# A graph layer on one core: gathered rows pre-multiplied and summed onto x, keys and values beside the first gathers, the feed-forward front beside the later ones

### What is the reference?

```python
xn = _layernorm(x)
# graph part
gathered = edge_val[:, None] * xn[edge_col]
e1 = segment_sum(gathered, edge_row, N)
gnn = (xn - e1 * (learnable_diag + 1.0)) @ weight + bias
# mixing part: linear attention, keys and values normalised over their 64 lanes
q, k, v = split(xn @ Wqkv.T)                   # to heads
k, v = inst_norm(k), inst_norm(v)
mix = (q @ (k.T @ v) / N) @ Wout.T + bout
x = x + gnn + mix
# feed-forward part: slice attention
y = _layernorm(x)
slice_weights = softmax(((y @ W_x + b_x) @ W_slice + b_slice) / temp)
slice_norm = slice_weights.sum(nodes)
slice_token = (slice_weights.T @ (y @ W_fx + b_fx)) / (slice_norm + 1e-5)
attn = softmax((slice_token @ W_q) @ (slice_token @ W_k).T * SCALE)
x = x + ((attn @ (slice_token @ W_v)).T spread by slice_weights) @ W_out + b_out
```

### Which lines change?

The sort stage no longer computes keys and values. It computes for each two blocks the normalised rows, their transposes, and the rows times the graph weight already scaled by -(diag + 1), and stores these products; the gather takes them. x is loaded once and stays resident, and the gathered sums are added onto it, so that the gather's blocks need neither a transpose of the sums nor a product with the graph weight nor a second load of x. Step masks and the normalisation move from VectorE to ScalarE; small weights are folded within the sort. The indices are made chunk by chunk, and gathers begin after the first chunk. In the gather, the first 40 rounds run keys and values (5 blocks per 2 rounds), the last 58 rounds the feed-forward front (5 blocks per 3 rounds) with statistics taken for 5 blocks at once.

```diff
...
-        xn_d = nc.dram_tensor("xn_table", (NPAD, D), F32).ap()
+        y_d = nc.dram_tensor("message_rows", (NPAD, D), F32).ap()
...
+                for k in range(XA // NXB):
+                    load_x(sp, k * NXB, NXB).then_inc(a_x, 16)
...
             @block.tensor
...
-                for slot, step in ((3.5, transpose_xn), (4.5, keys), (5.5, values), (9.7, dots)):
-                    steps += both(slot, step)
+                steps += [(7.2, transpose_xn), (9.8, y_rows)]
                 pipeline(pe, steps)
...
+                def y_rows(q, par):
+                    pe.wait_ge(b_xnt, q + 1)
+                    pe.wait_ge(b_wm2, 1)
+                    later(pe, b_yc, q)
+                    for k in range(2):
+                        for c in range(KC):
+                            last = nc.tensor.matmul(py[:, k * D:(k + 1) * D], xnt[:, k, c * P:(c + 1) * P], wm2[:, c, :],
+                                                    start=(c == 0), stop=(c == KC - 1))
+                    last.then_inc(b_y, 1)
...
             @block.vector
...
-                steps += [(2 * WID + 2 * s + 1.2, steps_of(s)) for s in range(NS)]
                 steps += [(3 * WID + 0.3, records), (2 * WID + 11, summed), (2 * WID + 12, positions)]
-                for slot, step in ((0.4, stats), (0.7, mean_var), (1.2, var_eps), (2.2, inverse), (2.4, masked_rstd),
-                                   (2.7, shift), (3.1, normalise), (6.7, square_sums), (7.1, variances),
-                                   (7.4, products), (8.4, inverse_kv), (8.7, scaled_values)):
-                    steps += both(slot, step)
+                steps += [(0.8, stats(0)), (2.7, stats(1)), (3.2, mean_var(0)), (3.3, mean_var(1)), (4.7, inverse),
+                          (5.1, shift)]
                 pipeline(dve, steps)
...
+                pipeline(act, [(3.9, root), (5.5, fold_out), (6.0, normalise(0)), (6.5, normalise(1)), (8.5, xn_t), (11.0, y_out)]
+                         + [(2 * WID + 0.7 + 2 * s, steps_of(s)) for s in range(NS)])
...
+        KP, FP = 2, 3
+        NK = 5
+        KR = 20 * KP
+        NM = -(-NBLK // NK)
+        KW, FW, XW = KP * RT / NK, FP * RT / NK, 3
...
+        def phases(engine, gather, key_steps, between, block_steps, end_steps):
+            stage(engine, gather, key_steps, KP, 0, KW, KP)
+            between()
             flag = engine.value_load(apart[0:1, 0:1], min_val=0, max_val=1)
+            rest = NBLK - KR
+            hold = (rest - FP * (NM - 1)) * RT
             with engine.If(flag == 0):
+                stage(engine, gather, block_steps, FP, KR, FW, rest - FP * (NM - 1), hold=hold)
...
+                with pool.Fori(1, NBLK + 1) as turn:
+                    for u in range(RT):
                         pool.wait_ge(c_apart, 1)
                         for k, (q0, _) in enumerate(HALF):
                             if u == q0:
                                 pool.wait_ge(c_idx[k], turn)
                         pool.wait_ge(c_xfree[u], turn)
-                        pool.indirect_dma_start(out=X[:, u, :], out_offset=None, in_=xn_d,
+                        pool.indirect_dma_start(out=X[:, u, :], out_offset=None, in_=y_d,
...
+                def keys(t, k, m):
+                    pe.wait_ge(c_xt[k], 16 * (m + 1))
+                    later(pe, k_k, t)
+                    keys_values(k, 0).then_inc(k_keys, 1)
+
+                def values(t, k, m):
+                    later(pe, k_vs, t)
+                    keys_values(k, 1).then_inc(k_vals, 1)
...
+                        nc.tensor.matmul(px, ones3[:, :], b1_3[:, :], start=True, stop=False)
+                        pe.wait_ge(c_xt[k], 16 * (m + 1 + uses(k)))
+                        for c in range(KC):
+                            nc.tensor.matmul(px, xt[:, k, c * P:(c + 1) * P], wx1[:, c, :], start=False, stop=False)
+                        nc.tensor.matmul(px, ident[:, :], row_of(t), start=False, stop=True).then_inc(d_mm, 1)
...
+                rest = [(21.4, transpose_y), (23.4, logits), (24.4, logits_rest), (32.4, slice_sums),
+                        (33.4, slice_sums_rest), (36.3, transpose_weights)]
+                phases(pe, [(u, tile(u)) for u in range(RT)], [(0.3, keys), (1.6, values), (7.7, dots)], mixing,
+                       [((0.5, XW), x1(lambda m, k: NBLK * RT if isinstance(m, int) and m == NM - 1 else
+                                             m * (FP * RT) + (KR * RT + k * XW - 2)))] + rest,
+                       [((0.5, XW), x1(lambda m, k: NBLK * RT))] + rest)
...
+                steps = [((3.2, XW), stats), ((3.9, XW), mean_var), ((18.5, 0), inverse), ((19.2, 0), shift),
+                         (20.2, normalise), (25.9, maxima), (26.3, minus_maxima), (30.6, inverses), (31.4, slice_weights),
+                         (39.6, add_norms)]
+                phases(dve, [(-0.5, blocks(0, mid)), (mid - 0.5, blocks(mid, RT))] + [(u, add(u)) for u in range(RT)],
+                       [(4.2, square_sums), (5.4, inverse_kv), (6.0, products), (6.7, scaled_values)], mixing, steps, steps)
...
```

More of the change, by code:

```diff
@@ L580, in pipeline @@
                 round_(q, q % 2, lambda late: 0 <= q - late < NQ)
[L582 to L588, removed]
         with nc.Block() as block:
@@ L606, in store_transposed @@
[L606 to L615, removed]
@@ L624, in _ @@
+                load_x(sp, XA, NXL).then_inc(b_xl, 16)
+                with sp.Fori(0, NQ) as q:
+                    stores(q)
+                sp.wait_ge(b_xst, 16 * NQ)
+                sp.wait_ge(b_yst, 16 * NQ)
+                sp.wait_ge(b_w, NBW * 16)
             @block.gpsimd
             def _(pool):
+                link = Chain(pool, b_plchain)
+                pool.wait_ge(b_w, NBW * 16)
+                link(pool.tensor_tensor(row1, row1, row1b, ALU.add))
+                for parts3, r in ((b1_3, row1), (b2_3, row2)):
+                    split_rows(link, pool, parts3[:, :], r, ident, r1[:, 1, 0:D], r1[:, 1, D:2 * D], r1[:, 2, 0:D])
@@ L661, in xn_t @@
[L661 to L675, removed]
@@ L783, in _, with transpose_xn @@
-                steps = [(15.7, rank_start), (2 * WID + 0.9, clear_perm), (2 * WID + 8.9, destinations)]
+                def transpose_xn(q, par):
+                    pe.wait_ge(b_xn, 2 * q + 2)
+                    later(pe, b_xnt, q)
+                    for k in range(2):
+                        for c in range(KC):
+                            last = nc.tensor.transpose(ptr[:, k * D + c * P:k * D + (c + 1) * P],
+                                                       xnb[:, k, c * P:(c + 1) * P], ident[:, :])
+                    last.then_inc(b_tr, 1)
@@ new lines, in mean_var, with step, inverse @@
+                def mean_var(k):
+                    def step(q, par):
+                        dve.wait_ge(b_stat, 4 * q + 2)
+                        nc.vector.sem_inc(passed, 1)
+                        nc.vector.bn_aggr(mv[:, k, :], st6[:, k, :]).then_inc(b_stat, 1)
+                    return step
+                def inverse(q, par):
+                    dve.wait_ge(b_sd, q + 1)
+                    later(dve, b_xn, 2 * q)
+                    nc.vector.reciprocal(rstd[:, :], sd[:, :]).then_inc(b_rstd, 1)
@@ L1215, in gps_layer @@
         e_st = sem("e_st")
-        def rounds(engine, gather, block_steps, first=0, at_end=None):
-            def part(steps, k):
-                return [(slot - k * RT, f) for slot, f in steps if k * RT <= slot < (k + 1) * RT]
-            s0, s1, s2 = [part(block_steps, k) for k in range(3)]
-            end0 = part(at_end or block_steps, 0)
-            def run(*parts):
-                steps = [(slot, f, t) for part, t in parts for slot, f in part]
-                for _, f, t in sorted(steps, key=lambda s: s[0]):
-                    f(t)
-            with engine.Fori(first, first + LAG) as i:
-                run((gather, i))
+        TLG = ((0, 1), (1, 4), (4, 9), (9, NCH))
@@ new lines, in group_of, with in_order @@
+        def group_of(c):
+            return next(k for k, (a, b) in enumerate(TLG) if a <= c < b)
+        def in_order(m, gather, block_steps, n_rounds, first, width, rounds_here, blocks_here, late_blocks, hold):
+            steps = []
+            for r in range(rounds_here):
+                for slot, f in gather:
+                    steps.append((slot + r * RT, f, first + n_rounds * m + r))
+            period = n_rounds * RT
+            for k in range(NK):
+                for slot, f in block_steps:
+                    first_at, apart_by = slot if isinstance(slot, tuple) else (slot, width)
+                    for late in range(2):
+                        held = isinstance(m, int) and m - late == NM - 1
+                        at_slot = first_at + k * apart_by + (hold if held else 0)
+                        if at_slot // period == late and k < (blocks_here, late_blocks)[late] and (k == 0 or apart_by > 0):
```

(167 more changed lines are left out.)

863 lines of the change are left out of this document (353 added, 510 removed).

### What did one profiled run look like?

One profiled execution on the slowest core, in us unless ns is written; L12 is line 12 of the kernel. 1 busy time (PEld: TensorE's weight loads), 2 busy tenths in 40 slices (PEclk: granted clock), 3 DMA queues, 4 the chain that ended last, 5 costly groups with the idle time before them and its releaser, 6 DMA issues. The chain is left out here.

```text
span 4029.3 us, 65783 instructions
## 1 busy us (share of the span) xinstructions
PE 3123.2 (78%) x12821; PEld 1935.5 (48%) x12821; DVE 2515.4 (62%) x7790; ACT 1125.4 (28%) x4133; POOL 2118.7 (53%) x2226
## 2 busy tenths in 40 slices
PE   7677777777776776878888888888888888887698
PEld 3334444444443443455555555555555555554476
DVE  9666666667666664666666666666666666664211
ACT  2211121121111110233433433433343433433100
POOL 5032332332322335777777777777777777774022
PEclk9788888888888875899999999999999999998799
DMA  1111111111101102444444444444444444447154
GB/s 42 42 31 32 31 30 33 30 30 32 31 30 30 33 22 71 121 129 126 127 130 126 126 129 126 127 129 126 127 130 127 128 129 126 127 129 83 62 184 158
DMA packets 204229, 360.87 MB, mean 90 GB/s; under 512 B 47737, under 2 KB 120746, under 8 KB 204198
## 3 DMA queue, kind: packets, MB, share of 16 engines
q0 software_dynamic: 97216, 234.52, 21.8%
q1 hardware_dynamic: 103764, 123.07, 9.6%
q10 hardware_dynamic: 3218, 2.92, 0.3%
HBM read 291.07 MB, written 69.26 MB: 89 GB/s over the span
## 5 line engine op out<-in xcount | busy, mean ns | idle before, releaser
L1298 POOL DMA_INDIRECT X<-xn_table,idxs x1666 | 1606.5, 964 | 522.2 <-issue 512.9
L1392 PE MATMUL pacc<-X,ohw 128*128 128x256 f32 x3332 | 1097.0, 429 | 325.9 <-DVE big L1496 152.4
L1496 DVE TENSOR_TENSOR big<-pacc,big 128x256 f32 x1666 | 700.0, 420 | 751.9 <-PE pacc L1392 506.0
L636 POOL DMA_INDIRECT sorted_edges<-recs,pos x392 | 391.5, 999 | 1078.1 <-DVE recs L893 967.5
L1392 PEld LDWEIGHTS pacc<-X,ohw 128*128 128x128 f32 x3332 | 600.2, 205 | 741.7 <-issue 514.8
L1476 DVE TENSOR_SCALAR ohw<-ion,place_c,weight_c 128x128 f32<-128x128 f32 x1683 | 615.4, 367 | 0.8 <-PEq L1049 0.8
L759 PE MATMUL pkv<-wkv,xnt 128*128 128x512 f32 x784 | 488.5, 757 | 1.3 <-DVE vsb L963 0.7
L732 PE MATMUL pperm<-val,place 128*128 128x96 bf16 x1568 | 173.9, 268 | 255.2 <-DVE val L871 254.3
L828 DVE TENSOR_TENSOR ohb<-blk,iob 128x784 f16<-128x784 f16 x196 | 110.7, 565 | 319.4 <-PE pr L716 319.3
L732 PEld LDWEIGHTS pperm<-val,place 128*128 128x128 bf16 x1568 | 131.3, 119 | 323.5 <-DVE val L871 319.3
L836 DVE TENSOR_REDUCE raw<-pr 128x4 int32<-128x392 f32 x392 | 218.4, 557 | 83.6 <-PE pr L708 82.6
(11 more groups left out here) (287 smaller groups left out, 4326.5 us busy)
## 6 DMA issues: line engine op xcount, KB each, us to landing
X<-xn_table,idxs POOLq DMA_INDIRECT x1666, 2.8
slice_weights_t<-swt SPq DMA_DIRECT2D x98, 256.0 KB, 2.9
st<-slice_weights_t SPq DMA_DIRECT2D x98, 256.0 KB, 2.6
xn_table<-xnb SPq DMA_DIRECT2D x98, 128.0 KB, 1.7
xn_transposed<-xnt SPq DMA_DIRECT2D x98, 128.0 KB, 1.7
xt<-xn_transposed SPq DMA_DIRECT2D x98, 128.0 KB
xs<-in_x SPq DMA_DIRECT2D x97, 128.0 KB
xr<-in_x SPq DMA_DIRECT2D x97, 128.0 KB
```

Of the source, the lines that this page charges most:

```text
L636: pool.indirect_dma_start(out=rec_d, out_offset=bass.IndirectOffsetOnAxis(ap=pos[:, par, 2 * s + h:2 * s + h + 1], axis=0), in_=recs[:, pa ...
L1298: pool.indirect_dma_start(out=X[:, u, :], out_offset=None, in_=xn_d, in_offset=bass.IndirectOffsetOnAxis(ap=idxs[:, u:u + 1], axis=0)).the ...
L1392: nc.tensor.matmul(pacc[:, BANK[u], 0:D], ohw[:, u, :], X[:, u, :], start=True, stop=True).then_inc(c_xfree[u], 1)
L1496: nc.vector.tensor_tensor(to, pacc[:, BANK[u], 0:D], to, ALU.add).then_inc(c_acc, 1)
```

### What were the times without the change?

| | |
|---|---|
| time, median of 3 | 4025.97 us (4020.07 to 4035.93) |
| profiled execution, its time and its span | 4030.93 us, 4029.3 us |
| PE busy (matmul) | 3123.2 us, 78% |
| DVE busy | 2515.4 us, 62% |
| POOL busy | 2118.7 us, 53% |
| ACT busy | 1125.4 us, 28% |
| DVE, one product of values and their scale (128x512) | 687 ns |
| DVE, one step mask (99x256) | 320 ns |
| DVE, one normalised block (128x256) | 407 ns |
| DVE, one weighted one-hot of a tile (128x128) | 367 ns |

### Did it help?

The kernel now needs 3.9% more time.

The changed kernel takes 4182.11 us, median of 4 runs (4178.77 to 4185.83), against 4025.82 us: 1.0386 times as long, 95% interval 1.0363 to 1.0408. It is slower. The profiled execution spans 4180.8 us.

The account below looks back on a forecast made before the run. The prediction took the sort as bound by GpSimd waiting for VectorE, the gather stage by GpSimd's gathers and issue. From 4,026 us it took 640 (sort) and 20 (earlier gathers), added 110 (gather stage): 3,475 us, range 3,350 to 3,640.

Parts of the forecast that it names:

- 110 us for the whole gather stage: Gather stage: 110 us added for work moved in from the sort, with gathers waiting in the first 40 rounds.
- GpSimd's pace of 1.27 us per tile: Gather stage before the change: gathers and their issue fill GpSimd's time, 1.27 us per tile, 2,115 us for all 1,666.
- 14.5 us per pair of blocks, to save 640 us: Sort stage: a pair of blocks falls from 27.6 to 14.5 us, so 49 pairs save about 640 us.
- 20 had been forecast: Between sort and gather: gathers start some 20 us sooner after the sort.
- about 10 us of work per pair and VectorE about 11: Sort stage: work left per pair once keys and values move out, about 10 us on TensorE, about 11 on VectorE.
- the way to be slower that the prediction named: Sort at 22 us per pair, saving only 274 us, plus 323 us of tile hold-ups: 4,055 us; slower given 0.03.
- keys and values hold up the tiles by 323 us: Gather stage: single-buffered chain of keys and values delays in-order tiles 3.3 us for each of 98 blocks, 323 us.
- TensorE at 47 us and VectorE at 38 and more, both full: First 40 gather rounds: per 34 tiles and five blocks, against 43 us of GpSimd, both engines full, so gathers wait.

### Why was the prediction wrong?

The forecast was 3,475 us, faster; the kernel took 4182.11 us against 4025.82 us, slower. The main cause: in the last 58 rounds of the gather stage, where the feed-forward front runs beside the gathers, TensorE and VectorE wait for each other in turn because steps that need each other's results stand 0.3 to 1.5 tiles apart in the engines' fixed orders. These rounds took 1,662 us instead of 1,255. With every operation kept and these distances widened to 3 tiles or more, they took 1,268 us and the kernel 3783.06 us, faster than before the change. Of some 700 us that the forecast missed, 418 lie in the gather stage and 282 ahead of it.

- **The step that failed most: 110 us for the whole gather stage.** The stage grew by 528 us, 122 in the first 40 rounds and 407 in the last 58. For the first 40 the forecast compared sums of busy time with GpSimd's pace of 1.27 us per tile. For the last 58 it said only that the blocks come denser, made no sum, and priced no wait. In those rounds TensorE was busy only 76% and VectorE 52%. In 1,000 us of them TensorE stood idle for 238, 166 of these waiting for slice weights, for statistics and for normalised rows (61.2 + 57.4 + 47.0). An engine that works in a fixed order is held up by one step: when the product of a block waits for the statistics of the block before, VectorE must first add the tiles that stand ahead of these statistics, and TensorE's next tiles, for which VectorE then waits, stand behind the product. The old order left 7 tiles between the normalised rows and their transpose and 3 between slice weights and their sums; the new one leaves 1.2 and 1.0. All this could be read from the slot numbers of the two kernels.
- **The parts of that cause.** With the products of the blocks 8 tiles apart instead of 3 and the other distances kept, the rounds took 1,608 us; with the other distances widened and the products kept close, 1,391 us; with these widened and the products 6 tiles apart, 1,268 us. The gains do not add up: while one wait stays, it takes over part of what another gave up. In the first of these runs the wait for slice weights grew from 61.2 to 97.0 us in 1,000. Two other cures were not tried: a second buffer for the product, and a place for VectorE's loads of block numbers where no block waits.
- **Rivals.** GpSimd's stalls all stood where it waits for indices that ScalarE copies. With GpSimd copying them itself the rounds took 1,667 us, and it waited for TensorE instead. With 267 us of products left out of TensorE's work they took 1,624 us, at a lower clock, and the waits for VectorE stayed. With all work kept and only the order changed they took 1,268 us. Neither supply nor amount of work was the limit.
- **The sort: 14.5 us per pair of blocks, to save 640 us.** This was right in direction and wrong in size. A pair fell from 27.6 to 20.3 us. The gathers also began 22 us behind the last scatter instead of 50, a gain of 28 us where 20 had been forecast. The first gather came 378 us earlier instead of 660. The forecast took busy times at the old clock, 0.85, and left TensorE about 10 us of work per pair and VectorE about 11. Without keys and values the granted clock fell to 0.59, and the work was 14.5 us (71% of 20.3) and 13.7 us (67%). With eight products of no use added per pair the clock was 1.00, a pair took 17.3 us and the kernel 4062.44 us. So 3.0 of the missing 5.8 us are shown to go with the low clock, filler included. VectorE's work stayed at 13.6 us there, so its term was too small whatever the clock. What holds the rest was not taken apart. It may be the chain of ranks between TensorE and VectorE; the way to be slower that the prediction named put a pair at 22 us for it, nearer to the 20.3 than the forecast.
- **The strongest way to be slower that it named: keys and values hold up the tiles by 323 us.** The mechanism, one in-order step holding up the tiles, was the right one, but the prediction looked for it beside the wrong rounds. Keys and values run beside the first 40 rounds, which took 122 us more; the last 58, for which it named no such wait, took 407 more. For 34 of the first tiles the forecast had TensorE at 47 us and VectorE at 38 and more, both full. Measured were 40 and 32 us of work in 49 us, or 81% and 64%. What the 122 us consist of was not tried alone. Waits of TensorE for the scaled values, 107.6 us in these rounds, are nearly of that size, but that they are the cause is only argued.

### What carries over to other kernels?

Where engines run fixed orders, read the distance between each step and the step on the other engine that needs it, in units of the work in between, before adding up busy times. Here a stage with no engine over 76% busy and unchanged mean durations of gathers, their products and additions was a stage of waits. Cure all short distances together: mending one alone brought 54 of 394 us. Taking work off TensorE can lower its clock for what remains (0.85 to 0.59 in the sort), so price what remains at both levels.

### What was not expected of the hardware?

Adding 128x128 by 128x256 products of no use to the sort made it shorter, from 20.3 to 17.3 us per pair, because the granted clock rose from 0.59, a mean of the two levels of 1.2 and 2.4 GHz, to 1.00, the upper level. TensorE's busy share there was much the same in all three kernels: 73% at 0.85 before the change, 71% at 0.59 after it, 77% at 1.00 with the added products. In the gather stage the clock went with the waits as well: 0.89 with them, 0.97 without, for the same operations.
